# Listing the neighbours of ranks 0 to 15 once per row, with the lists handed round through memory

## What was changed

`list_tops` before held, for each of four groups of ranks below 16, the same row in all 2, 4 or 8 partitions that share it, found the whole list in each, and picked each partition's part by multiplying with 0 or 1. Now one list of 16 rows a graph, 288 entries deep, is found once, a row a partition. SyncE stores it in memory and reads it back by 128 small transfers into the index columns. The rounds come to 77 instead of 134 (36 for ranks 0 to 15, where four groups took 14, 36, 19 and 24, and the same 41 for the seven lists of ranks 16 to 127). Steps 4 and 7 get 3 and 7 rounds, before 6 and 11.

```diff
-            col = 0
-            for split in SPLITS:
...
-                for s in range(split):
-                    nc.vector.tensor_scalar(sb["pick"][:, col:col + 1], bits[:], float(s), None, ALU.is_equal)
-                    col += 1
-                v.drain()
...
-ROUNDS_EARLY, ROUNDS_LATE = 6, 11
+DEEP_ROWS = 16
+ROUNDS_EARLY, ROUNDS_LATE = 3, 7
+
+
+def top_lists():
+    return [(0, DEEP_ROWS, DEEP)] + [(first, rows, cap) for first, rows, split, cap in TOPS if split == 1]
...
             def load_top(k):
-                if k >= len(tops):
+                if k >= len(lists):
                     return
                 after(sp, top_used, k - 1)
-                u = tops[k]
+                first, rows, _ = lists[k]
                 for b in range(S.B):
-                    src = d["ranked"][b][u.first:u.first + u.rows, 0:S.N][:, None, :].to_broadcast([u.rows, u.split, S.N])
-                    sp.dma_start(top_row[k % 2][b * 16:(b + 1) * 16, :], src).then_inc(top_ready[k % 2], 16)
+                    sp.dma_start(top_row[k % 2][b * rows:(b + 1) * rows, :], d["ranked"][b][first:first + rows, 0:S.N])\
+                        .then_inc(top_ready[k % 2], 16)
+
+            def share_deep():
+                sp.wait_ge(deep_listed, 1)
+                sp.dma_start(d["deep"], deep[:]).then_inc(deep_stored, 16)
+                sp.wait_ge(deep_stored, 16)
+                for u in tops:
+                    if u.split == 1:
+                        continue
+                    own = u.cap // u.split
+                    for b in range(S.B):
+                        r0 = b * DEEP_ROWS + u.first
+                        for r in range(u.rows):
+                            p0 = b * DEEP_ROWS + r * u.split
+                            sp.dma_start(sb["index"][p0:p0 + u.split, u.col:u.col + own],
+                                         d["deep"][r0 + r:r0 + r + 1, 0:u.cap].rearrange("o (s k) -> (o s) k", k=own))\
+                                .then_inc(deep_shared, 16)
...
                         while listed < tops_listed(b, i == 7):
                             load_top(listed + 2)
+                            if listed == 0:
+                                share_deep()
                             listed += 1
             store_table(S.B - 1)
+            sp.wait_ge(deep_shared, 16 * sum(S.B * u.rows for u in tops if u.split > 1))
...
             def list_tops():
-                for k, u in enumerate(tops):
-                    r, rounds = top_row[k % 2], -(-u.cap // 8)
+                cols = {u.first: u.col for u in tops if u.split == 1}
+                for k, (first, _, cap) in enumerate(lists):
+                    r, rounds = top_row[k % 2], -(-cap // 8)
...
-                    own = u.cap // u.split
-                    mine = top_found[:, 0:own]
-                    if u.split > 1:
-                        mine = chosen[:, 0:own]
-                        col = sum(s for s in SPLITS if s > u.split)
-                        for s in range(u.split):
-                            part, pick = top_found[:, s * own:(s + 1) * own], sb["pick"][:, col + s:col + s + 1]
-                            if s == 0:
-                                nc.vector.tensor_scalar(mine, part, pick, None, ALU.mult)
-                            else:
-                                nc.vector.scalar_tensor_tensor(mine, part, pick, mine, ALU.mult, ALU.add)
-                            v.drain()
-                    nc.vector.tensor_scalar(sb["index"][:, u.col:u.col + own], mine, -1.0, sb["base"][:], ALU.mult, ALU.add)
+                    listed = deep[:] if k == 0 else sb["index"][:, cols[first]:cols[first] + cap]
+                    nc.vector.tensor_scalar(listed, top_found[:, 0:cap], -1.0, sb["base"][:], ALU.mult, ALU.add)
                     v.drain()
+                    if k == 0:
+                        v.sem_inc(deep_listed, 1)
                     yield 2.6
```

More of the change, by code:

```diff
@@ L233 @@
 CAPS = (28, 20, 17, 14, 13, 12, 10)
-SPLITS = (8, 4, 2)
 TILES = len(CAPS)
@@ L394, in _ @@
             v.drain()
-            col = 0
-            for split in SPLITS:
-                nc.vector.tensor_scalar(bits_i[:], part_i[:], split - 1, None, ALU.bitwise_and)
-                v.drain()
-                nc.vector.tensor_copy(bits[:], bits_i[:])
-                v.drain()
-                for s in range(split):
-                    nc.vector.tensor_scalar(sb["pick"][:, col:col + 1], bits[:], float(s), None, ALU.is_equal)
-                    col += 1
-                v.drain()
             for k in range(S.T):
@@ L610, in _ @@
                 nc.vector.tensor_tensor(sb["at"][:, q, :], sb["at"][:, q, :], sb["caps"][:], ALU.subtract)
-ROUNDS_EARLY, ROUNDS_LATE = 6, 11
+DEEP_ROWS = 16
+ROUNDS_EARLY, ROUNDS_LATE = 3, 7
+def top_lists():
+    return [(0, DEEP_ROWS, DEEP)] + [(first, rows, cap) for first, rows, split, cap in TOPS if split == 1]
 def top_rounds():
-    return [-(-cap // 8) for _, _, _, cap in TOPS]
+    return [-(-cap // 8) for _, _, cap in top_lists()]
 def tops_listed(b, late):
@@ L659, in attention_phase @@
         top_found = buf("top_found", [P, 8 * -(-DEEP // 8)], FP16)
-        chosen = buf("chosen", [P, max(cap // split for _, _, split, cap in TOPS if split > 1)])
+        deep = buf("deep", [P, DEEP], UINT32)
         slots = [buf(f"slots{w}", [P, CAPS[0] * S.C]) for w in range(2)]
@@ L678, in attention_phase @@
         top_ready = [sem(f"top_ready{w}") for w in range(2)]
-        row_used, top_used, normed, ramped, weighed, slots_free, summed = (
-            sem(n) for n in ("row_used", "top_used", "normed", "ramped", "weighed", "slots_free", "summed"))
+        row_used, top_used, normed, ramped, weighed, slots_free, summed, deep_listed, deep_stored, deep_shared = (
+            sem(n) for n in ("row_used", "top_used", "normed", "ramped", "weighed", "slots_free", "summed", "deep_listed",
+                             "deep_stored", "deep_shared"))
         tabled = [sem(f"tabled{w}") for w in range(2)]
@@ L694, in attention_phase @@
         JA, JV = n_act(JOBS - 1), n_vec(JOBS - 1)
-        tops = top_units(S.B)
+        tops, lists = top_units(S.B), top_lists()
         table = d["table"].rearrange("(b n) c -> b n c", b=S.B)
@@ L1696, in build @@
     d["graph_table"] = [nc.dram_tensor(f"graph_table{b}", [S.N + 1, S.C], FP32).ap() for b in range(S.B)]
+    d["deep"] = nc.dram_tensor("deep_lists", [P, DEEP], UINT32).ap()
     d["swap"] = [nc.dram_tensor(f"swap{k}", [P, cap // split * S.C], FP32).ap()
@@ L1717, in build @@
             ("index", [P, index_columns(S.B)], UINT32), ("place", [P, S.B * S.T], UINT32), ("slot", [P, DEEP], FP32),
-            ("base", [P, 1], FP32), ("pick", [P, sum(SPLITS)], FP32), ("wt_q", [P, len(TAUS)], FP32),
+            ("base", [P, 1], FP32), ("wt_q", [P, len(TAUS)], FP32),
             ("caps", [P, units], FP32), ("at", [P, len(TAUS), units], FP32), ("weights", [P, PER_GRAPH], FP32),
```

## The computation

```python
attn = g0 * attn + g1 * adj[:, None]
attn = jax.nn.softmax(attn, axis=-1)
...
vals = jnp.where(nd[..., None], x[:, None, :, :], jnp.inf)
s = jnp.sort(vals, axis=2)
...
for tau, w in zip(TAUS, WTS):
    pos = tau * jnp.maximum(nv - 1, 0)
    lo, hi = floor(pos), ceil(pos)
    agg = agg + w * (v_lo + frac * (v_hi - v_lo))
out = x + agg
```

## Where the time went without the edit

| what | value |
|---|---|
| median of 3 runs | 5467.49 us |
| the profiled execution, and its span | 5469.23 us, 5467.4 us |
| busy in the span: TensorE matmul, VectorE, ScalarE, GpSimd | 45%, 73%, 28%, 30% |
| mean granted TensorE clock | 0.671 |
| attention phase: first and last bias of a step | 786.8 us, 3874.8 us |
| step 4 of graph 3, from its bias to that of the next step | 49.2 us, VectorE busy 42.25, TensorE 30.83 |
| the 49 us that hold most of step 7 of graph 3 | VectorE busy 39.94, TensorE 33.60 |
| the 49 us after those, the projections of graph 4 | VectorE busy 12.79, TensorE 46.34, clock 0.50 |

### Profiler output for the unedited kernel

The page is one execution under the profiler, slowest core; times in us unless marked ns, Lnnn a source line. Parts: engine busy times, 40 slices in busy tenths (PEclk is TensorE's granted clock), DMA queues, the critical chain, the costliest instruction groups (busy, mean ns, idle before and its releaser), DMA issues. The chain is left out here.

```text
span 5467.4 us, 50922 instructions
## 1 busy us (share of the span) xinstructions
PE 2483.5 (45%) x16403; PEld 1552.4 (28%) x16403; DVE 4018.2 (73%) x7742; ACT 1508.5 (28%) x2347; POOL 1616.7 (30%) x1533
## 2 busy tenths in 40 slices
PE   1111158876776876776776776776400000000005
PEld 0101126543443444444444444444300000000003
DVE  6776626588689689689689689689682799998752
ACT  1333316443343343343343343343300000000000
POOL 0111100034034034034034034034267830288331
PEclk5555559787787787787777787777755555555555
DMA  2323111021021021021021021021012640011000
GB/s 59 92 92 92 54 23 30 10 47 27 6 46 27 9 45 24 11 41 29 12 41 27 18 41 28 16 37 26 13 21 46 56 26 0 8 22 21 10 10 21
DMA packets 232002, 173.01 MB, mean 32 GB/s; under 512 B 179060, under 2 KB 179124, under 8 KB 231348
## 3 DMA queue, kind: packets, MB, share of 16 engines
q0 software_dynamic: 51072, 63.94, 7.5%
q1 hardware_dynamic: 82848, 95.21, 6.3%
q10 hardware_dynamic: 97812, 10.56, 2.4%
HBM read 139.46 MB, written 30.13 MB: 31 GB/s over the span
## 5 line engine op out<-in xcount | busy, mean ns | idle before, releaser
L779 POOL DMA_INDIRECT slots<-graph_table,n_index x798 | 787.8, 987 | 2375.6 <-DMA feature_table<-k_h 1256.0
L829 PE MATMUL ps_att<-kT,qT 64*128 64x512 f32 x2048 | 761.7, 881 | 786.0 <-DVE neg_max L1053 764.9
L904 ACT ACTIVATE prob<-neg,neg_max 128x1024 f32<-128x1024 f32 x512 | 588.4, 1149 | 1124.2 <-DVE neg_max L1053 1122.1
L1053 DVE CUSTOM_DVE_ANT_0 neg<-ps_att,bias_t 128x1024 f32<-128x1024 f32 x512 | 606.1, 1221 | 256.6 <-PE ps_att L829 233.8
L1646 PE MATMUL ps_mlp<-k_ident,mix 128*64 128x128 f32 x64 | 15.3, 420 | 1440.9 <-ACT mix L1666 1440.9
L910 ACT COPY probT<-ps_att 128x1024 f32<-128x1024 f32 x512 | 515.0, 1006 | 560.1 <-PE ps_att L840 559.3
L840 PE MATMUL ps_att<-k_ident,prob 128*128 128x128 f32 x4096 | 633.5, 304 | 56.0 <-ACT probT L910 56.0
L840 PEld LDWEIGHTS ps_att<-k_ident,prob 128*128 128x128 f32 x4096 | 505.5, 156 | 393.8 <-issue 363.4
L829 PEld LDWEIGHTS ps_att<-kT,qT 64*128 64x128 f32 x2048 | 244.0, 256 | 1056.5 <-DVE neg_max L1053 814.7
L852 PE MATMUL ps_att<-probT,vals 128*64 128x128 f32 x8192 | 517.9, 280 | 8.8 <-ACT probT L910 8.8
L1427 POOL DMA_INDIRECT gvals<-feature_table,n_index x309 | 390.5, 1264 | 402.8 <-DVEq L1509 308.9
(11 more groups left out here) (210 smaller groups left out, 4675.7 us busy)
## 6 DMA issues: line engine op xcount, KB each, us to landing
iadj<-in_adj SPq DMA_DIRECT2D x64, 512.0 KB, 4.2
adj_t<-in_adj SPq DMA_DIRECT2D x64, 512.0 KB, 3.7
row<-ranked_rows SPq DMA_DIRECT2D x56, 256.0 KB, 2.7
slots<-graph_table,n_index POOLq DMA_INDIRECT x798
gvals<-feature_table,n_index POOLq DMA_INDIRECT x309, 2.7
top_row<-ranked_rows SPq DMA_DIRECT2D x88, 32.0 KB
gstage<-feature_table,n_index POOLq DMA_INDIRECT x151, 2.7
k_x<-in_x SPq DMA_DIRECT2D x8, 256.0 KB, 6.1
```

Of the source, the lines that this page charges most:

```text
L779: nc.gpsimd.indirect_dma_start(out=slots[n % 2][:, s * S.C:(s + 1) * S.C], out_offset=None, in_=d["graph_table"][b], in_offset=bass.Indire ...
L829: last = nc.tensor.matmul(bank(2 * e + half), qT[r:r + S.D, hp, i * P:(i + 1) * P], kT[r:r + S.D, hp, half * BANK:(half + 1) * BANK], star ...
L904: nc.scalar.activation(prob[e][:], neg[e][:], ACT.Exp, scale=-1.0, bias=neg_max[u][:, h:h + 1], accum_out=row_sum[u][:, h:h + 1]).then_inc ...
L1053: nc.vector.tensor_tensor_reduce(out=neg[e][:], in0=bank(2 * e, 2), in1=bias_t[u][:], scale=-1.0, scalar=3.0e38, op0=ALU.add, op1=ALU.min, ...
```

## Measured

New time over old: 0.9892, so faster.

The changed kernel took 5406.9 us, the median of 4 runs (5403.42 to 5412.51), beside 5466.45 us for the kernel before (4 runs, 5464.62 to 5469.45): a ratio of 0.9892, with a 95% interval of 0.9874 to 0.9909. That is 59.5 us or 1.1% less. The profiled execution of the changed kernel took 5412.51 us, with a span of 5410.7 us, 56.7 us less than the span before.

A forecast was written before the change was run, and what follows sets the result against it. VectorE was taken to set the pace in steps 4 and 7. Gains of 31 us plus graph 0's 4.5 us (step 4), 21 (step 7), 5 (picks) and 3 (masks), together 65 us, gave 5403 us, range 5375 to 5428.

The forecast's parts named there:

- the picks: The 22 picks of the parts in the list work, partly exposed: dropping them was to give some 5 us.
- the masks: Masks no longer built in the opening phase: predicted to give 3 us.
- Step 4: Last pair of this step in each graph loses three rounds, 10.38 to about 5.9 us: 4.5 us a graph.
- Step 7: 11 rounds behind three pairs; last three hidden, only the second pair's fourth round counts: 8 times 2.66 or 21 us.
- The transfers hide: 128 small transfers on SyncE around the change from graph 3 to 4 should hide, costing no time.
- The rival: Each small transfer takes 1.29 us, 165 us in all, delaying graphs 3 and 4: near 5485 us; chance of slower 0.04.

## Review

### Why the prediction was right, and where it was off

**The main cause: VectorE was the pace of the attention where it had side work, and 57 of its 134 list rounds went.** The prediction was 5403 us and 5406.9 us was measured. With 57 rounds of nothing put back in the same steps the kernel took 5469.9 us, 1.0007 of the kernel before (0.9997 to 1.0017). The rounds are the gain, and nothing else is a large part of it. In that kernel's profiled execution the attention still ended 6.6 us earlier than before, and the phases behind it took 6.5 us longer: what is left for the picks, the masks and the rest, and what the missing step below cost, are of one size and cancel.

**Not all of the removed time counts.** The prediction said that 150 us of VectorE's time bring 65 us, because a pair of heads without side work lasts as long as TensorE and ScalarE need. VectorE's busy time fell by 146.9 us and the time by 59.5 us. At the end of step 4 of graph 3 the three removed rounds took a pair from 10.38 to 6.25 us, and a 3.87 us wait for scores came in their place.

**Step 4: right, a little too high.** It forecast 4.5 us a graph or 36 us, from a pair without side work of 5.9 us in graph 0. With the rounds put back in step 4 alone the kernel took 5438.3 us, 31.4 us more. The term was mis-sized because a pair at this place lasts 6.25 us, so that it can give 4.1 us and not 4.5. Read over all graphs the gain here was 29.6 us: graphs 1 to 5 gave 4.0 to 4.8 us each, graphs 0, 6 and 7 only 1.8 to 3.2 us; why these three gave less was not tried.

**Step 7: the mechanism held, the size was too low.** The prediction held that the last three of the 11 rounds ran beside TensorE's tail, its work after the last scores of a graph, and were free. With three rounds put back exactly there, 64 us of VectorE in all, the kernel took 5408.92 us, 2.0 us more. But it gave step 7 only one round a graph, 21 us, and some 5 us for the picks, and the traces show 36.2 us. A good part of the difference is in graph 7: it had 9 rounds in this step and has 4, since the lists are done earlier. Behind its second pair all four rounds went, and the pair shrank from 13.05 to 6.10 us. Graph 7 gained 10.2 us where the sum had 2.66. Graphs 3 to 5 gained 5.0 to 5.7 us each. There lists now end inside the step: the last round of a list has no `match_replace`. In graph 3 the two pairs with rounds behind them took 12.19 and 9.36 us in place of 13.06 and 13.05, which is 4.6 us, the one round of 2.66 us and 1.9 us for two such ends.

**The transfers hide: right.** The rival had them at 1.29 us each, 165 us on SyncE. They took 0.32 us each, 40.92 us in all, and were over before the queue was needed. With the store and the transfers left out the kernel took 5404.47 us, 2.4 us less and inside the spread.

**The step that was missing: a cost in a phase that the change does not touch.** The sum ended with the attention phase, where the profiled executions show 64.1 us gained; the forecast was 65. That the two are so close is partly luck: step 4 was 6 us too high, step 7 at least 10 us too low, and the other steps and the projections lost 4.1 us that the sum did not have. From there to the end the changed kernel lost 7.4 us again. Without the masks (56 bytes a partition, 64 as laid out) every on-chip buffer declared behind them lies 64 bytes lower, and 64 transfers into one of these buffers, for which VectorE stands still, took 79.98 us in place of 73.54. With the masks' space kept unused they took 69.66 us and the kernel 5397.69 us; with the memory tensors put back in their old places instead, the transfers took 81.96 us and the kernel 5407.7 us. These are one run each, but the length of the last stretch parts the eight kernels that were profiled cleanly: the kernel before and the one with the space kept have 1544.8 and 1541.3 us, the changed kernel and the five others 1550.7 to 1553.0 us. So the placement on chip does it, as far as single runs can show; how it does, and which buffer's address matters, was not tried. Each of these transfers moves 27 KB in pieces of 128 bytes (32 channels of 4 bytes), and the buffer that they write starts on a multiple of 256 bytes in the two kernels with the short stretch and 64 bytes below one in the six others. The Trainium skill, DMA: Bandwidth & Descriptors, section How a descriptor splits into AXI transactions, says that a piece of a transfer which does not start on a 256-byte boundary costs extra beats, for bytes that are fetched and not used. Here the bytes are fetched from `swap`, whose start is a multiple of 256 bytes in all eight kernels, and it is the side written that moved off such a boundary. So no run here shows that rule at work, and that the written side's alignment costs time is a guess.

### What to carry to other kernels

Price side work by the gap that it makes between two units of the main work, gap by gap: what counts is the excess over the time that the slower partner needs, and a stretch in which the engine waits anyway takes in three rounds for nothing. Follow the sum past the phase of the change: when a buffer is dropped, everything declared behind it moves, and a phase with many small transfers can get slower, here by 7.4 us against 64.1 gained. After such a change compare the transfer times of untouched phases and, if they moved, give the space back.

### What the runs showed of the hardware

- The time of 64 transfers of 27 KB into an on-chip buffer depended on where the buffer lay: 69.66 and 73.54 us in two profiles, 79.96 to 81.96 us in six with the buffer 64 bytes lower, with the same 64 transfers in all. With the masks' space kept unused, so that the buffer lay where it had, VectorE's wait for them fell from 142.7 to 132.5 us, by more than the 136.5 us of the kernel before would have it; where the rest comes from is open.
- A small transfer in SyncE's queue took 0.32 us to issue where its pieces are few (2 to 8 rows of 96 to 216 bytes), one in ScalarE's queue a median of 1.29 us where 27 to 72 KB go in pieces of 32 to 128 bytes. Whether the queue or the pieces make the difference was not tried.
